# The experts' lead-in, moved into the last segments of the cross-attention before it

## What was changed

The stages' code is wrapped in `run(after)` functions, so that a stage can issue pieces of the next one. The cross-attention issues the experts' whole preparation of the first eight batches in its last three segments. The first half of that stage's buffers is laid where the cross-attention's last quad no longer reads. Banks of PSUM differ: the places go to bank 0 and the dispatched tokens to banks 0 and 1. The last six copies of dispatched tokens stand on ScalarE after the cross-attention's own work. The other stages are wrapped without another change.

```diff
 def l1_cross(core, psum, before, inp):
+    cx, ctxT, kexp = pair("ctx", ...), sb("ctxT", ...), pair("kexp", ...)
+    qT = pair("qT", [P, QUAD * P])
+    z0, zT0, zT1 = ...
+    v = pair("v", [P, QUAD * H, VW])
+    stage.early_end = nc.sbuf_base
...
     def tensor(pe):
...
                 turn_second(p)
+            if c and not h:
+                pe.wait_ge(core.opened, 6)
+                after["input"](0)
+            elif p and not c:
+                after["dispatch"](0)
+                after["dispatch"](1)
...
                 hidden(p, 0)
...
                 hidden(p, 2)
                 hidden(p, 3)
             if h:
...
                 turn_first(h)
+            elif c:
+                after["input"](1)
+            else:
+                after["dispatch"](2)
+                after["dispatch"](3)
             if c:
                 values(c, 0, 0) ... turn_weights(c, 1, 1)
             if h:
                 queries(h)
+            elif c:
+                after["router"]()
             if c:
                 turn_weights(c, 1, 2)
                 turn_weights(c, 1, 3)
                 values(c, 1, 0) ... values(c, 1, 3)
                 if h:
...
                 else:
                     pe.wait_ge(sem["u2"], p.at + UNIT)
+                    after["logits_read"]()
                 project(c)
+                if not h:
+                    after["places"]()
             if p:
                 feed(p, 0)
+                if not c:
+                    after["dispatch"](4)
                 feed(p, 1)
+                if not c:
+                    after["dispatch"](5)
+                    after["dispatch"](6)
+                    after["dispatch"](7)
...
     def scalar(act):
             if l:
                 context_copy(l)
+            elif c and not h:
+                after["input"](0)
+            elif not c:
+                after["slots"](0)
+                after["slots"](1)
             if p:
                 hidden_copy(p, 0)
...
             if h:
                 first_copy(h)
+            elif c:
+                after["input"](1)
...
     def gpsimd(pool):
             if l:
                 roots(l, 1)
+            elif h:
+                after["roots"](0)
+                after["roots"](1)
             if p:
                 roots(p, 3)
             if h:
                 weights(h, 1)
...
     def vector(dve):
             if h:
                 maximum(h, 0)
                 subtract(h, 0, c)
+            if c and not h:
+                after["choose"]()
             if c:
                 second_sum(c)
                 second_statistics(c)
+            if c and not h:
+                after["keys"]()
+                after["slots"](0)
+                after["slots"](1)
+            elif not c and not h:
+                after["slots"](4)
...
             if h:
                 subtract(h, 1, c)
             if l:
                 first_statistics(l)
+            elif h:
+                after["statistics"](0)
+                after["statistics"](1)
             if p:
                 third_statistics(p)
             if h:
                 denominators(h, 1)
                 reciprocals(h, 1)
             if l:
                 values_copy(l, c)
+            elif h:
+                after["normalise"](0)
+                after["normalise"](1)
+            elif c:
+                after["slots"](2)
+            else:
+                after["slots"](5)
+                after["slots"](6)
             if p:
                 normalise_third(p, 0)
                 normalise_third(p, 1)
+                if c and not h:
+                    after["slots"](3)
+                elif not c:
+                    after["slots"](7)
                 residual(p)
...
-def moe(core, psum, before, inp, out):
+def moe(core, psum, before, inp, out, early, late):
...
     def tensor(pe):
+        def run(after):
+            stage.enter(pe)
             pe.wait_ge(sem["padded"], 1)
-        turn_input(1, 0)
-        turn_input(1, 1)
-        router(1)
-        places(1)
-        for n in range(N):
-            dispatch(1, n)
             with pe.Fori(1, core.loop_end - STEP, STEP) as i:
                 iteration(i, True)
...
     def scalar(act):
-        input_copy(1, 0)
-        input_copy(1, 1)
-        for n in range(N):
-            slots_copy(1, n)
+        def run(after):
+            for n in range(2, N):
+                slots_copy(1, n, 0)
+            stage.enter(act)
...
     def vector(dve):
-        for s in range(STREAMS):
-            statistics(1, s)
-        for s in range(STREAMS):
-            normalise(1, s)
-        best(1)
-        choose(1)
-        finish(1)
-        keys(1)
-        for n in range(N):
-            slots(1, n)
```

More of the change, by code:

```diff
@@ L105, in enter, with last @@
         engine.sem_inc(self.core.entered, 1)
+    def last(self, engine, name):
+        engine.wait_ge(self.named[name], 1 + UNIT * (self.core.n_batch // QUAD))
     def over(self, engine):
@@ L486, in vector, with segment @@
[L486 to L492, removed]
+        def run(after):
+            stage.enter(dve)
+            def segment(c, h, p, l):
+                if l:
+                    statistics(l)
+                if c:
+                    keys_copy(c, 0)
+                if p:
+                    out_copy(p, 1)
+                if h:
+                    deviations(h)
+                if c:
+                    keys_copy(c, 1)
+                if p:
+                    divide(p, 1)
+                if c:
+                    keys_copy(c, 2)
+                if h:
+                    newton(False)
+                if l:
+                    normalise(l, c)
+                if p:
+                    out_copy(p, 2)
+                if h:
+                    newton(False)
+                if c:
+                    keys_copy(c, 3)
+                if p:
+                    out_copy(p, 3)
+                if h:
+                    values_copy(h)
+                if p:
+                    divide(p, 2)
+                    divide(p, 3)
+                if h:
+                    newton(True)
+                if c:
+                    out_copy(c, 0)
+                if h:
+                    scale(h)
+                if c:
+                    divide(c, 0)
+                if h:
+                    rest(h, 0)
+                    rest(h, 1)
+                if p:
+                    residual(p)
+            first = Quad(1, 0)
+            statistics(first)
+            blank(dve, 0, sem["zeros"])
+            normalise(first, None)
+            dve.wait_ge(sem["ones"], 2)
+            segments(dve, N_QUADS, segment)
+            dve.wait_ge(sem["x_out"], 1 + UNIT * N_QUADS)
@@ L513, in second_rest, with segment @@
                 pool.tensor_copy(parts[w][:, :, LO[w][1], :], parts[w][:, :, LO[w][0], :]).then_inc(sem["parts"], UNIT // 2)
[L515 to L530, removed]
+        def run(after):
+            stage.enter(pool)
+            def segment(c, h, p, l):
+                if p:
+                    for m in range(4):
+                        mask(p, m)
+                if c:
+                    halves(c)
+                    second_rest(c)
+                if l:
+                    ln.rsqrt(pool, l)
+                if p:
+                    for m in range(4, NM):
+                        mask(p, m)
+            ln.rsqrt(pool, Quad(1, 0))
+            blank(pool, 1, sem["zeros1"])
+            segments(pool, N_QUADS, segment)
+        return dict(run=run)
     def scalar(act):
-        stage.enter(act)
         def tanh(q, m, before):
@@ L568, in out_copy, with run, segment @@
             act.copy(yT[:], psum[:, ODD, :]).then_inc(sem["yT"], UNIT)
[L570 to L604, removed]
+        def run(after):
+            stage.enter(act)
+            def segment(c, h, p, l):
+                if h:
+                    queries_copy(h, 1)
+                    squares(h)
+                if p:
+                    tanh(p, 7, True)
+                if c:
+                    tanh(c, 0, p)
+                if p:
+                    exp(p, 7)
+                if c:
+                    for m in range(1, 4):
+                        tanh(c, m, p)
+                        exp(c, m - 1)
+                    exp(c, 3)
+                    tanh(c, 4, p)
+                    tanh(c, 5, p)
+                if l:
+                    input_copy(l, c)
+                if c:
+                    tanh(c, 6, p)
+                    exp(c, 4)
+                if p:
+                    out_copy(p)
+                if c:
+                    exp(c, 5)
+                if l:
+                    queries_copy(l, 0)
+                if c:
+                    exp(c, 6)
+            first = Quad(1, 0)
+            input_copy(first, None)
+            queries_copy(first, 0)
+            segments(act, N_QUADS, segment)
+        return dict(run=run)
     def tensor(pe):
-        stage.enter(pe)
```

(232 more changed lines are left out.)

1276 lines of the change are left out of this document (555 added, 721 removed).

## The program it belongs to

```python
# _L1_xattn_ref: self-attention on the diagonal, cross-attention to 77 rows, a feed-forward; a layer norm after each
x = _ln(tgt + sa, ln1_g, ln1_b)
a = softmax(einsum('bhnd,bhmd->bhnm', qh, kh) / sqrt(d))
x = _ln(x + ca, ln2_g, ln2_b)
ff = relu(x @ lin1_w.T + lin1_b) @ lin2_w.T + lin2_b
return _ln(x + ff, ln3_g, ln3_b)

# _L1_ffn_ref, on the layer norm of x: E = 8 experts, 2 for each token, 38 places for each expert and batch
logits = einsum('btc,ce->bte', x, router_w) + router_b
top_k_logits, expert_indices = top_k(logits, 2); expert_probs = softmax(top_k_logits)
pos = cumsum(one_hot, axis=0) * one_hot - 1          # place of each token in its expert's buffer
expert_inputs = buf.at[ei, pos].add(x)               # dispatch
h = einsum('eti,eih->eth', einp2, w_c_fc) + b_c_fc
g = einsum('eti,eih->eth', einp2, w_gate) + b_gate
o = einsum('eth,eho->eto', silu(h * g), w_c_proj) + b_c_proj
# each token then takes its two rows of o, weighted by expert_probs
```

## Where the time went without the edit

| | |
|---|---|
| median of 3 runs | 2278.32 us |
| profiled execution, its time | 2274.95 us |
| profiled execution, its span | 2273.1 us |
| TensorE busy, share of the span | 80% |
| VectorE busy | 76% |
| ScalarE busy | 66% |
| GpSimd busy | 53% |
| TensorE's mean granted clock | 0.892 |

### Its profile

The page is one execution under the profiler, slowest core; times in us unless marked ns, Lnnn a source line. Parts: engine busy times, 40 slices in busy tenths (PEclk is TensorE's granted clock), DMA queues, the critical chain, the costliest instruction groups (busy, mean ns, idle before and its releaser), DMA issues. The chain is left out here.

```text
span 2273.1 us, 50874 instructions
## 1 busy us (share of the span) xinstructions
PE 1814.5 (80%) x16174; PEld 1326.1 (58%) x16174; DVE 1719.4 (76%) x4051; ACT 1493.4 (66%) x2635; POOL 1211.0 (53%) x1170
## 2 busy tenths in 40 slices
PE   3777777599999954545478589999959999999998
PEld 2565555366666641222255467777746777777776
DVE  5899997488889859999778468888856665666653
ACT  1788888477777755555468567777725666666665
POOL 2566666388888866878767358888840000000000
PEclk9999999699999985555589789999989999999999
DMA  5000000111111020000000000000000000000000
GB/s 145 2 1 0 0 0 2 32 24 34 22 22 33 15 95 18 0 0 0 1 1 0 12 10 6 9 6 6 1 1 1 10 9 9 0 9 9 9 9 10
DMA packets 63113, 32.44 MB, mean 14 GB/s; under 512 B 27736, under 2 KB 59568, under 8 KB 63024
## 3 DMA queue, kind: packets, MB, share of 16 engines
q1 hardware_dynamic: 60576, 30.42, 5.1%
q10 hardware_dynamic: 2448, 0.90, 0.2%
HBM read 27.12 MB, written 4.19 MB: 14 GB/s over the span
## 5 line engine op out<-in xcount | busy, mean ns | idle before, releaser
L3203 DVE SCALAR_TENSOR_TENSOR m_z<-psum,bias_col,m_hb 128x304 f32<-128x304 f32 x256 | 134.6, 532 | 145.4 <-ACT m_hb L3048 134.2
L215 POOL TENSOR_SCALAR mln_ve<-mln_mv 128x4 f32<-128x4 f32 x16 | 3.8, 237 | 432.7 <-DVE mln_mv L193 432.7
L3048 ACT ACTIVATE m_hb<-psum,bias_col 128x304 f32<-128x304 f32 x256 | 131.1, 512 | 139.6 <-PE psum L2944 137.6
L2947 PE MATMUL psum<-m_xt,w_gate 128*128 128x304 f32 x512 | 174.4, 422 | 7.6 <-DVE m_z L3203 7.2
L1438 POOL TENSOR_TENSOR x_gated<-x_score,x_gate 128x1232 f32<-128x1232 f32 x64 | 168.8, 2638 | 13.1 <-ACT x_score L1373 11.3
L2944 PE MATMUL psum<-m_xt,w_fc 128*128 128x304 f32 x512 | 174.3, 422 | 0.6 <-ACT m_xt L3040 0.6
L2956 PE MATMUL psum<-m_hid,w_proj 128*128 128x304 f32 x512 | 170.2, 419 | 0.0
L500 POOL TENSOR_SCALAR_AFFINE_SELECT a_prob<-a_prob 128x1024 f32<-128x1024 f32 x128 | 137.6, 1097 | 52.0 <-ACT a_prob L545 51.3
L1380 ACT COPY x_pT<-psum 77x512 f32<-77x512 f32 x256 | 135.8, 581 | 42.9 <-PE psum L1251 41.3
L1445 POOL TENSOR_TENSOR x_gated<-x_gated,x_rden 128x1232 f32<-128x1232 f32 x64 | 143.8, 2247 | 32.8 <-DVE x_rden L1524 27.5
L539 ACT ACTIVATE a_prob<-psum 128x1024 f32<-128x1024 f32 x128 | 129.5, 1030 | 45.5 <-PE psum L649 27.0
(11 more groups left out here) (407 smaller groups left out, 5565.9 us busy)
## 6 DMA issues: line engine op xcount, KB each, us to landing
x_ctx<-in_ctx_dram SPq DMA_DIRECT2D x32, 154.0 KB
x_mask<-in_mask_BxSxS_ik_dram SPq DMA_DIRECT2D x64, 77.0 KB, 2.6
x_resident<-in_x_dram SPq DMA_DIRECT2D x8, 512.0 KB, 7.3
out_dram<-x_resident SPq DMA_DIRECT2D x8, 512.0 KB, 3.2
x_gate<-in_fside_BxSxS_dram SPq DMA_DIRECT2D x16, 154.0 KB, 2.5
w_fc<-in_L_ffn_w_c_fc_dram SPq DMA_DIRECT2D x1, 2048.0 KB, 10.0
w_gate<-in_L_ffn_w_gate_dram SPq DMA_DIRECT2D x1, 2048.0 KB, 15.0
const<-in_const_dram SPq DMA_DIRECT2D x1, 607.0 KB, 7.5
```

What stands on the lines that cost most here:

```text
L2947: pe.matmul(psum[:, 4 + k % 2, 0:N * K], core.w_gate[:, e, f * P:(f + 1) * P], rhs, start=True, stop=True).then_inc(sem["g_ps"], PER_STEP)
L3048: act.activation(hb[:, k % 2, :], psum[:, 2 + k % 2, 0:N * K], ACT.Identity, bias=bias[:, fcb + k:fcb + k + 1]).then_inc(sem["h"], PER_STEP)
L3203: dve.scalar_tensor_tensor(out=z[:, k % 2, :], in0=psum[:, 4 + k % 2, 0:N * K], scalar=bias[:, gb + k:gb + k + 1], in1=hb[:, k % 2, :], op ...
```

## Forecast, written ahead of the run

The prediction took a chain through all engines, no single engine's work, to bound the seam. Its terms, -27.7 + 0.5 + 10.5 + 2.5 + 2.5 = -11.7 us, led from 2278.3 to 2266.5 us, range 2257 to 2274.

## On the chip

The kernel needs nearly the same time, 0.31% less.

The changed kernel took 2272.09 us (median of 15 runs, 2266.75 to 2277.54), the kernel before 2278.88 us (median of 15 runs, with the three of the table above; fourteen took 2275.51 to 2285.49 us, one took 8115.7). The ratio is 0.9969, with a 95% interval of 0.9959 to 0.9979: 7.1 us faster, 4.8 to 9.3 (2278.88 times 1 minus the ratio). The profiled execution of the changed kernel took 2272.09 us.

What follows compares the result with a forecast made beforehand.

Steps and rivals of the forecast that it cites:

- the tail: Cross-attention's last segments: added work lies partly on the path, costing 10.5 us up to the last quad and 2.5 in the last segment.
- The stall for the experts' first input: Before the last quad's feed-forward: TensorE's transposes wait for VectorE's late normalisation, so the feed-forward's first matmul slips about 8 us.
- The second transposes and the router: Behind the feed-forward's matmul in the cross-attention's tail: transposes 0.6 us and router 1.8 us at full clock.
- The last segment: Cross-attention's end: dispatches between the feed-forward's halves and selection matrices between the last operations add 2.5 us.
- The experts' start: At the seam: the experts can start about 0.5 us after the cross-attention's last x.
- The experts' slow start: First expert matmuls: TensorE idles before the last x, so they run slowly for some 5 us, costing 2.5.
- The rival in the prediction: Last two segments: stall lowers TensorE's clock, contention stretches VectorE's pieces; adds some 17 us, about 2283 us; no separate chance.
- VectorE's normalisation: Experts' input, after the denominators in the cross-attention's tail: 1.11 us in the lead-in, but the same kind took 3.07 there.

## Looking back

### Why the prediction was right on the direction and too large on the gain

The predicted time was 2266.5 us, the measured one 2272.09: inside the range of 2257 to 2274, but a gain of 7.1 us (4.8 to 9.3) where 11.7 was forecast. (2278.3 less 11.7 is 2266.6; the tenth is rounding.)

**The main cause.** The change faces 27.7 us, from the cross-attention's last x to the first expert matmul, in which a chain went through all engines and none was full. It cut them to 1.4 us, and paid 15.0 us for it by making the cross-attention's tail longer (38.5 to 53.5 us from VectorE's last subtraction to the last x) and 1.1 us by starting the experts at TensorE's low clock. With the dispatch rounds alone put back behind the cross-attention, the kernel was 2.7 us faster than before (-0.2 to 5.7), and the seam, from that subtraction to the first expert matmul, 2.8 us shorter: the rounds, which take 11.4 us behind the cross-attention and cost 1.5 us inside it, carry three quarters of what the change gained at the seam (8.5 of 11.3 us). The statistics, normalisation, transposes, router, choice and places, without which the rounds could not have moved, save 16.3 us and lengthen the tail by 13.5.

**The step that was mis-sized: the tail.** The sum had 10.5 us up to the last quad and 2.5 in the last segment, 13.0; it took 15.0.
- The stall for the experts' first input was forecast at about 8 us and took 8.1. TensorE executed in the order written, its transposes stood ahead of the feed-forward, and VectorE normalised their input only after the denominators. With these transposes put behind the feed-forward's matmuls, the stall was gone and the kernel was 10.5 and 13.7 us faster than before in two comparisons; but the tail was only 1.3 us shorter than in the changed kernel (52.2 us), for the reason given with the rival below.
- The second transposes and the router were forecast at 2.4 us at full clock. The tail lost 2.9 us up to the second half's weights and 1.2 more up to the projection, 4.1 in all. They themselves were as long as the sum had them (0.60 and 1.85 us), but of the router only the 1.2 reached the tail. The term that the sum put at nothing is the low clock for the work behind the stall, 2.4 us: the clock was 0.55 in the 8 us from 4 us after the subtraction, in which TensorE was busy for 3.25, and 0.98 in the same 8 us with the transposes put behind. The feed-forward's first matmul took 1.93 us instead of 1.10, and from its start to that of the third 5.97 us went by (1667.88 to 1673.85) instead of 3.54 (1652.33 to 1655.87).
- The last segment was forecast at 2.5 us and took 2.8 (15.0 less 12.2). With the rounds put back the tail was 1.5 us shorter, so not all of the 2.8 is theirs.

**Smaller terms.** The experts' start was forecast 0.5 us after the last x and came after 1.4: the last dispatch's matmul and copy still run then, at clock 0.50 (the matmul took 1.35 us, the copy ended at 1712.74). The experts' slow start was forecast at 2.5 us and took 1.1. By the rows the sum is -27.7 + 1.4 + 15.0 + 1.1 = -10.2 us, where the forecast had -11.7.

**What is left.** The times gave 7.1 us (4.8 to 9.3), 10.2 lies just outside. The missing 3 us are not at the seam or in the experts: the seam repeats within 0.1 us in a second trace, and the kernel before with the new buffer order alone took the same time (1.0001, 0.9989 to 1.0014). The stages ahead of the seam vary more than that from one execution to the next: the last subtraction started anywhere from 1650.4 to 1660.4 us in eight traces of these kernels. The other kernels' times agree with their seams (2.7 against 2.9 us with the rounds put back; 13.7 and 10.5 against 11.3 and 11.4 with the transposes behind the feed-forward; 17.8 against 16.6 with the waits filled). So I take the 3 us for spread, which is argued, not shown: the stages ahead of the seam were wrapped in new functions, and two traces with the old ones are too few to exclude that this costs something.

**The rival in the prediction** was a stall that keeps the clock low through the last segments. In the changed kernel it did not come in that form: the clock was back at 1.00 by 16 us after the subtraction and stayed there until 32, and the low stretch behind that (0.57 from 32 to 36 us) has its like in the kernel before (0.75 and 0.83 from 20 to 28). It came in the order with less stall: with the transposes behind the feed-forward, TensorE stood only for 1.85 and 0.73 us, but then ran at 0.50 for 16 us, busy for 15.16 of them, and of the 6.2 us by which the second half's weights were turned earlier than in the changed kernel, 1.3 were left at the last x. With 16 matmuls that nothing reads in those two waits the clock stayed at 1.00 until 24 us after the subtraction, and the last x came 5.1 us earlier still. The Trainium skill, "TensorE: Matmul & The Clock Gate", section "What's actually happening", says that a gate passes all or half of the clock's pulses according to how busy the engine has been recently; the two levels are what the windows show, and the filled waits agree with the rule. The 16 us at 0.50, in which the profile has the engine busy for 15.16, do not follow from it if busy is what the profile calls busy; there the measurement decides.

**VectorE's normalisation** was sized by a row in which the same kind of operation took 3.07 us for four batches next to GpSimd's work, against 1.11 in the lead-in. It took 4.07 us for eight, more than half of it in one batch: the longest single one took 2.34 us, the median 0.34, while GpSimd's multiplication of the weights ran for 2.25 us from 1664.91. The Trainium skill, "SBUF — State Buffer", section "SBUF: two separate sides", states that the port pair that the two engines share is an exclusive lock, taken by a GpSimd operation or by a VectorE one in a two-port mode or with two SBUF inputs, and that the second to ask is held for the whole of the other's instruction. The trace agrees: one wait as long as one GpSimd instruction, not eight slow ones, and TensorE's second wait (1.76 us) is that batch's.

### What to carry to other kernels

Work that is moved into another stage's tail is placed on in-order engines, so its price is not its duration but the wait in front of it: give each engine the new piece only behind what it already has ready, and weigh each piece by the chain that it takes out of the seam against the tail that it adds. Here the dispatch rounds, once what they need stood in the tail, gave 8.5 of 11.3 us. After such a move, read the granted clock of the stretch before the durations: two waits of TensorE of under 2 us each, in an order that looked better, came with a low clock that cost 5 us in the matmuls that followed. And compare a seam by an interval between two events in the trace, which here repeated to 0.1 us where whole executions of the same kernel differed by up to 10.8 (2266.75 to 2277.54).

### What the runs showed of the hardware

- TensorE's granted clock stood at 0.50 for 16 us in which the engine was busy for 15.16 us, twice in the same place. In the changed kernel, with longer waits (5.87 and 1.76 us), it was below 1.00 from about 4 to 16 us after the subtraction and back at 1.00 until 32. The shorter waits were followed by the longer stretch at the low clock; why, these runs do not tell.
- 16 matmuls that nothing reads, 3.9 us of TensorE's time, made the kernel 6.9 us faster by the medians and the last x 5.1 us earlier in the traces.
- Without the dispatch rounds in the tail, the last quad's first feed-forward matmuls took 6.25 us, at clock 0.57 in the 8 us around them; with the rounds' first matmuls ahead of them they took 3.87.
- One VectorE operation of 0.34 us took 2.34 us beside one GpSimd instruction of 2.25 us, while the median of the eight of its row stayed at 0.34.
